# A fused two-layer block: first queries of layer 1 by token tile, and the fp8 row scales sent through device memory

## The diff under test

- VectorE normalizes tile 0 before it adds tile 1's residual. The first two head pairs of queries are computed tile by tile (128 columns each), tile 0's before tile 1 is normalized.
- The twelve scale columns and four down-scale columns lie in one tile `sc8` (128 x 16). One turn on TensorE, one copy on ScalarE, a store to device memory, and three loads that give each partition the same row replace the spreading matmuls and copies.
- The fp8 rounding on VectorE goes gate, up, down in place of down, gate, up; the scaling and the rounding of the down matrix stand behind the last normalized probabilities.

```diff
+SPLIT_QUERIES = 2
+SCALES8 = 2 * R1 + 2 * DC
...
+        sc8, sc8T = sb("sc8", [P, SCALES8]), sb("sc8T", [SCALES8, P])
+        ws8r, ws8u = sc8[:, 0:R1], sc8[:, R1:2 * R1]
+        wd8 = sc8[:, 2 * R1:].rearrange("p (n c) -> p n c", n=2)
...
+        lines = nc.dram_tensor("lines", (SCALES8, P), F32, kind="Internal").ap()
...
+                sp.wait_ge(sc8_turned, 1)
+                sp.dma_start(lines, sc8T[:, :]).then_inc(sc8_stored, 16)
+                sp.wait_ge(sc8_stored, 16)
+                row = lines.rearrange("r p -> (r p)").rearrange("(a n) -> a n", a=1)
+                sp.dma_start(wdrow[:, :, :].rearrange("p n d -> p (n d)"), row[:, 2 * R1 * P:].to_broadcast([P, 2 * D])).then_inc(wdrow_ready, 16)
+                for n in range(2):
+                    sp.dma_start(wrow[:, n, :], row[:, R1 * P * n:R1 * P * n + I1].to_broadcast([P, I1])).then_inc(wrow_ready, 16)
...
 # VectorE, order
                 quantized_turned0()
+                ln_norm(2, 0, X1)
                 add_feed_forward0(1)
                 ln_stats(2, 1, X1)
-                for t in tiles:
-                    ln_norm(2, t, X1)
+                ln_norm(2, 1, X1)
...
                     if g == 1:
-                        exponent(2)
+                        rounding_power(0)
                     if g == 2:
-                        exponent(0)
-                        rounding_power(0)
+                        exponent(1)
+                        rounding_power(1)
                     if g == 3:
-                        take_power(0)
-                        exponent(1)
+                        take_power(1)
                     for t in tiles:
                         normalized1(t, g)
                     if g == 0:
+                        exponent(0)
+                    if g == 1:
+                        add_power(0)
+                        take_power(0)
+                    if g == 2:
+                        add_power(1)
+                    if g == 3:
                         down_scaled8()
-                    if g == 1:
+                        exponent(2)
                         rounding_power(2)
                         add_power(2)
                         take_power(2)
-                    if g == 2:
-                        add_power(0)
-                    if g == 3:
-                        rounding_power(1)
-                        add_power(1)
-                        take_power(1)
...
 # ScalarE
-                def down_scales8():
-                    act.wait_ge(wdrow_made, 1)
-                    s.activation(flat(wdrow[:, :, :]), bank(7), ACT.Copy).then_inc(wdrow_ready, 1)
+                def scales_turned8():
+                    act.wait_ge(sc8_made, 1)
+                    s.activation(sc8T[:, :], bank(7)[0:SCALES8, 0:P], ACT.Copy).then_inc(sc8_turned, 1)
-                def rows8(n):
-                    act.wait_ge(wrow_made, n + 1)
-                    s.activation(halves(wrow[:, n, :]), banks(WROW_BANK, 2, 0, HALF1), ACT.Copy).then_inc(wrow_ready, 1)
...
                     if n == 2:
-                        exps1(0, 0)
-                        down_scales8()
-                        exps1(1, 0)
-                    if n == 3:
-                        rows8(0)
+                        for t in tiles:
+                            exps1(t, 0)
                     if n == 4:
+                        scales_turned8()
                         exps1(0, 1)
                         for t in tiles:
                             probabilities_turned1(t, 0)
-                        rows8(1)
                         exps1(1, 1)
...
 # TensorE
+                def queries_of1(t):
+                    pe.wait_ge(xnT_ready, TILES * 2 + t + 1)
+                    for n in range(SPLIT_QUERIES):
+                        for i in range(2):
+                            h = 2 * n + i
+                            for c in range(DC):
+                                last = mm(bank(n % 2)[:, D * i + P * t:D * i + P * (t + 1)], Wq1[:, c, HD1 * h:HD1 * (h + 1)], xnT[:, c, t, :],
+                                          start=(c == 0), stop=(c == DC - 1))
+                        if t == TILES - 1:
+                            last.then_inc(q1_made, 1)
...
+                def turn_scales8():
+                    pe.wait_ge(wd8_ready, 1)
+                    pe.wait_ge(wi8_ready, 2)
+                    turn(bank(7)[0:SCALES8, 0:P], sc8[:, :], ident[:, :]).then_inc(sc8_made, 1)
...
+                turn_normed(2, 0, bank(4)[:, 0:D])
+                pe.wait_ge(wq1_loaded, 16)
+                pe.wait_ge(x2_ready, 1)
+                queries_of1(0)
                 pe.wait_ge(x2_ready, TILES)
-                for t in tiles:
-                    turn_normed(2, t, bank(5 - t)[:, 0:D])
-                pe.wait_ge(wq1_loaded, 16)
-                pe.wait_ge(xnT_ready, TILES * 3)
+                turn_normed(2, 1, bank(5)[:, 0:D])
+                queries_of1(1)
                 pe.wait_ge(mask_ready, 1)
                 pe.wait_ge(v1_ready, 4)
                 for n in range(H1 // 2):
-                    queries1(n)
+                    if n >= SPLIT_QUERIES:
+                        queries1(n)
                     if n == 1:
                         turn_down8()
                     if n == 2:
                         for t in tiles:
                             scores1(t, 0)
-                        spread_down8()
-                    if n == 3:
-
-                        pe.wait_ge(wdrow_ready, 1)
-                        spread8(0)
                     if n == 4:
                         for t in tiles:
                             scores1(t, 1)
+                        turn_scales8()
                         for t in tiles:
                             turn_probabilities1(t, 0)
-
-                        pe.wait_ge(wrow_ready, 1)
-                        spread8(1)
```

More of the change, by code:

```diff
@@ L80 @@
 HALF1 = I1 // 2
-WROW_BANK = 6
+SCALES8 = 2 * R1 + 2 * DC
 WT8_BANKS = (2, 3)
@@ L159, in program @@
         ws8, wi8 = sb("ws8", [P, 2, R1]), sb("wi8", [P, 2, R1])
-        wd8 = sb("wd8", [P, 2, DC])
-        ws8u = sb("ws8u", [P, R1])
+        sc8, sc8T = sb("sc8", [P, SCALES8]), sb("sc8T", [SCALES8, P])
+        ws8r, ws8u = sc8[:, 0:R1], sc8[:, R1:2 * R1]
+        wd8 = sc8[:, 2 * R1:].rearrange("p (n c) -> p n c", n=2)
         wrow = sb("wrow", [P, 2, I1])
@@ L288, in program @@
             sem(n) for n in ("oh_ready", "wd_sel", "cnt8_made", "none_ready", "sel8_ready", "cnt82_made", "cnt82_ready", "ohc_ready", "wdp_made", "wdp_ready"))
[L289 to L292, removed]
+        colmax_ready, wdT_made, wd8_ready, wdrow_ready, sc8_made, sc8_turned, sc8_stored = (
+            sem(n) for n in ("colmax_ready", "wdT_made", "wd8_ready", "wdrow_ready", "sc8_made", "sc8_turned", "sc8_stored"))
+        wT8_made, wT8_ready, wrow_ready = (
+            sem(n) for n in ("wT8_made", "wT8_ready", "wrow_ready"))
         q1_ready, q1T_made, q1T_ready, sx_ready, gate1_made, up1_made, g1_ready, silu1_ready, u1_ready, t1_ready = (
@@ L649, in scales8 @@
                     link(v.tensor_reduce(ws8[:, n, :], W8[n][:, :, :], AXX, ALU.max, apply_absolute_value=True))
-                    link(v.tensor_scalar(ws8[:, n, :], ws8[:, n, :], 1.0 / FP8_MAX, None, ALU.mult))
+                    w = (ws8r, ws8[:, 1, :])[n]
+                    link(v.tensor_scalar(w, ws8[:, n, :], 1.0 / FP8_MAX, None, ALU.mult))
                     if n == 1:
                         dve.wait_ge(cnt82_ready, 1)
-                        v.scalar_tensor_tensor(ws8u[:, :], cnt82[:, :], 1.0, ws8[:, 1, :], ALU.min, ALU.mult)
-                    v.reciprocal(wi8[:, n, :], ws8[:, n, :]).then_inc(wi8_ready, 1)
+                        v.scalar_tensor_tensor(ws8u, cnt82[:, :], 1.0, w, ALU.min, ALU.mult)
+                    v.reciprocal(wi8[:, n, :], w).then_inc(wi8_ready, 1)
                 def down_scaled8():
-                    dve.wait_ge(wdrow_ready, 1)
+                    dve.wait_ge(wdrow_ready, 16)
                     link(v.tensor_tensor(W8[2][:, :, :], W8[2][:, :, :], wdrow[:, 1, :].unsqueeze(1).to_broadcast([P, R1, D]), ALU.mult))
@@ L710, in gate1 @@
                     dve.wait_ge(gate1_made, t + 1)
-                    dve.wait_ge(wrow_ready, 1)
+                    dve.wait_ge(wrow_ready, 32)
                     v.scalar_tensor_tensor(halves(g1[:, t, :]), banks(4 * t, 2, 0, HALF1), sx[:, t:t + 1], halves(wrow[:, 0, :]),
@@ L716, in up1 @@
                     dve.wait_ge(up1_made, t + 1)
-                    dve.wait_ge(wrow_ready, 2)
+                    dve.wait_ge(wrow_ready, 32)
                     v.scalar_tensor_tensor(halves(u1[:, t, :]), banks(4 * t + 2, 2, 0, HALF1), sx[:, t:t + 1], halves(wrow[:, 1, :]),
@@ L1041, in turned8 @@
                     s.activation(WT8[:, n, c, :], bank(WT8_BANKS[c])[:, 0:HALF1].bitcast(BF16), ACT.Copy).then_inc(wT8_ready, 1)
-                def rows8(n):
-                    act.wait_ge(wrow_made, n + 1)
```

(20 more changed lines are left out.)

## The computation

```python
x = x + _L0_xattn_ref(_layernorm(x), ctx, pos, pos, ...)
x = x + _L0_ffn_ref(_layernorm(x), ...)
x = x + _L1_xattn_ref(_layernorm(x), ctx, mask, Wq, Wk, Wv, Wo)     # q = text @ Wq, softmax(q k), @ v, @ Wo
x = x + _L1_ffn_ref(_layernorm(x), w_gate, w_up, w_down, up_idx, down_idx)

def _qlinear(qx, scale_x, scale, W, idx, out_idx=None):
    Wr = W[:, idx]
    w_scale = jnp.max(jnp.abs(Wr), axis=1, keepdims=True) / FP8_MAX
    qw = _fp8(Wr / w_scale)
    y = qx * scale_x @ (qw * w_scale).T * scale
```

## Where the time went without the edit

| what | before |
|---|---|
| time, median of 3 | 168.67 us |
| time of the profiled execution | 168.75 us |
| span of its slowest core | 167.0 us (all: 163.4 to 167.0) |
| TensorE busy | 145.3 us, 87% |
| VectorE busy | 130.8 us, 78% |
| ScalarE busy | 95.9 us, 57% |
| GpSimd busy | 58.0 us, 35% |
| chain that ended last | PE 48%, DVE 31%, ACT 12% |
| granted clock, 80 to 90 us | 0.83 of full speed |
| granted clock, 90 to 110 us | 1.00 |
| DMA share, 60 to 160 us | 0.00 to 0.01 |

### One profiled run, no edit

One profiled execution on the slowest core, in us unless ns is written; L12 is line 12 of the kernel. 1 busy time (PEld: TensorE's weight loads), 2 busy tenths in 40 slices (PEclk: granted clock), 3 DMA queues, 4 the chain that ended last, 5 costly groups with the idle time before them and its releaser, 6 DMA issues.

```text
span 167.0 us, 2973 instructions; the slowest of 8 cores (163.4 to 167.0 us)
## 1 busy us (share of the span) xinstructions
PE 145.3 (87%) x1127; PEld 109.1 (65%) x1127; DVE 130.8 (78%) x268; ACT 95.9 (57%) x214; POOL 58.0 (35%) x61
## 2 busy tenths in 40 slices
PE   5897497998798979998589999999999999979782
PEld 2474375655487737754358999998778788727441
DVE  7868879898857995889595599599999445699962
ACT  3677767676655665368352475927598631816520
POOL 8470039999803399000006056000000000213650
PEclk9999969999879999999978999998999998899999
DMA  4698999800799500000000000000000000000000
GB/s 126 137 207 307 296 295 283 237 25 6 230 269 321 190 6 0 0 0 0 0 4 0 0 2 0 4 0 0 0 2 4 0 0 0 0 0 4 0 30 33
DMA packets 8784, 12.58 MB, mean 75 GB/s; under 512 B 770, under 2 KB 7618, under 8 KB 8514
## 3 DMA queue, kind: packets, MB, share of 16 engines
q1 hardware_dynamic: 8354, 12.00, 24.8%
q10 hardware_dynamic: 416, 0.39, 0.7%
HBM read 12.13 MB, written 0.26 MB: 74 GB/s over the span
## 4 chain that ended last, share of the span: by engine, by line
PE 48%; DVE 31%; ACT 12%; issue 4%; DMA 2%; POOL 1%; POOLq 1%; ACTq 0%; DVEq 0%
PE psum L1392 7%; PE psum L1315 4%; PE psum L1354 4%; ACT work L1004 4%; PE psum L1214 3%; PE psum L1385 2%; PE psum L1302 2%; PE psum L1341 2%; DMA X<-in_x 2%; PE psum L1281 2%; DVE work L634 2%; DVE nmax L625 2%; ACT work L1012 1%; PE psum L1261 1%; PE psum L1269 1%
## 5 line engine op out<-in xcount | busy, mean ns | idle before, releaser
L1354 PE MATMUL psum<-xnT,Wq 128*128 128x256 f32 x64 | 17.1, 419 | 0.5 <-ACT xnT L902 0.5
L392 POOL TENSOR_SCALAR turned<-small,idxf 128x768 bf16<-128x768 f32 x6 | 13.1, 2202 | 11.7 <-DVE heads L505 11.7
L1399 PE MATMUL psum<-warm,onesb 128*128 128x512 bf16 x55 | 15.4, 420 | 1.7 <-POOL eps L360 1.7
L427 POOL TENSOR_TENSOR ternary<-ternary 128x704 f32<-128x704 f32 x1 | 1.7, 1672 | 42.1 <-DVE ternary L718 42.1
L1004 ACT ACTIVATE work<-psum,nmax 128x128 f32<-128x128 f32 x32 | 11.4, 382 | 8.1 <-DVE nmax L626 8.1
L1392 PE MATMUL psum<-heads,ternary 128*128 128x256 f32 x64 | 15.7, 395 | 0.0
L898 ACT ACT_TABLE_LOAD x11 | 14.1, 1283 | 2.0 <-issue 1.8
L1354 PEld LDWEIGHTS psum<-xnT,Wq 128*128 128x128 f32 x64 | 13.1, 212 | 2.6 <-issue 0.7
L1392 PEld LDWEIGHTS psum<-heads,ternary 128*128 128x128 f32 x64 | 12.3, 197 | 1.6
L1399 PEld LDWEIGHTS psum<-warm,onesb 128*128 128x128 bf16 x55 | 5.3, 105 | 8.1 <-issue 2.5
L518 DVE TENSOR_REDUCE nmax<-psum 128x8 bf16<-128x1024 f32 x8 | 9.8, 1221 | 1.0 <-PE psum L1228 0.9
(11 more groups left out here) (243 smaller groups left out, 373.2 us busy)
## 6 DMA issues: line engine op xcount, KB each, us to landing
Wq<-in_Wq SPq DMA_DIRECT2D x1, 2048.0 KB, 11.6
heads<-in_Wo SPq DMA_DIRECT2D x1, 2048.0 KB, 16.5
ternary<-in_Wg0T SPq DMA_DIRECT2D x1, 1024.0 KB, 7.9
ternary<-in_Wu0T SPq DMA_DIRECT2D x1, 1024.0 KB, 10.6
ternary<-in_Wd0T SPq DMA_DIRECT2D x1, 1024.0 KB, 14.6
Wg<-in_Wg SPq DMA_DIRECT2D x1, 640.0 KB, 10.7
Wu<-in_Wu SPq DMA_DIRECT2D x1, 640.0 KB, 11.0
Wd<-in_Wd1T SPq DMA_DIRECT2D x1, 640.0 KB, 8.4
```

The costliest lines, as they stand in the source:

```text
L392: p.tensor_scalar(OH[:, r, :], iota[:, :], idxf[:, DC + r:DC + r + 1], None, ALU.is_equal).then_inc(oh_ready, 1)
L1354: last = mm(bank(n % 2)[:, D * i:D * (i + 1)], Wq1[:, c, HD1 * h:HD1 * (h + 1)], xnT[:, c, :, :].rearrange("p t n -> p (t n)"), start=(c = ...
L1399: mm(bank(b), onesb[:, :], warm[:, :], start=True, stop=True)
```

## Measured

Faster: a run takes 3.3% less time than it did.

| what | before | after |
|---|---|---|
| time, median of 4 | 168.59 us | 163.0 us (162.79 to 163.31) |
| ratio, 95% interval | | 0.967 (0.964 to 0.970) |
| time of the profiled execution | 168.75 us | 162.79 us |
| span of its slowest core | 167.0 us | 161.1 us |
| last down projection of layer 0 to first scores, slowest core | 11.44 us | 8.39 us |

The kernel is 5.6 us faster. The last three rows come from the starts of three groups of instructions in the timelines and from the end of the span: the last down projection's matmuls, the mask row's matmul that opens the first scores, and VectorE's addition of the attention output. Only starts and distances within a core can be compared, since each core begins its own clock. Called here the entry, the stretch and the tail, they show 3.05 us, 2.51 us and 0.57 us.

What follows compares the result with a forecast made beforehand. TensorE was taken to set the pace where the change acts, VectorE close behind; 168.7 us less 2.2 us at the entry and 2.5 us for the spreading gave 164.0 us, with 162.0 to 166.4 us to hold 8 times in 10.

Steps and rivals of the forecast that it cites:

- The pace: Where the change acts, TensorE sets the pace, busy 9 tenths in nearly every slice from 85 to 140 us, VectorE close.
- The entry, up to the first scores: First two head pairs' queries by tile: about 4.4 us, half in the wait for tile 1, ending about 2.2 us earlier.
- the lowered clock: At the entry, the first two head pairs' 5.38 us run partly at a lowered clock, 0.83 granted from 80 to 90 us.
- The stretch behind the first scores: Spreading's weight loads, 4.3 us, leave TensorE against one turn of about 0.2 us; 2.5 of 4.1 us counted.
- the loops through VectorE: Scores, maxima, exponentials and normalized probabilities loop through VectorE, whose work up to the last probabilities shrinks only about 1 us.
- three ScalarE copies: With the spreading of the scales gone, ScalarE also loses three copies; no size given.
- What was forecast to be hidden: About 2.9 us more VectorE work behind the last probabilities fits its 4.21 us wait; the device memory trip costs nothing.
- The way to the slower side: Split queries wholly at the low clock, VectorE's longer list passing its wait, residual delayed: about 169.8 us; chance of slower 0.05.

Runs made afterwards that it cites:

- the kernel with the split entry alone: Kernel before with only the first queries by token tile and tile 0's earlier normalization: 180.19 us against 182.81 on the first chip, 166.08 against 168.62 on the second.

## Review

### Why the prediction was right, and which terms were off

The main cause of the measured 5.6 us: TensorE starts layer 1's scores 3.05 us earlier, because it computes the first token tile's queries while the second tile is normalized, and because its clock no longer falls behind that idle time. With that part alone put into the kernel before, the time from the last down projection of layer 0 to the first scores fell from 11.44 to 8.38 us and nothing behind it changed (43.3 us to the attention residual in both); with that part alone left out of the kernel after, 166.13 us were measured against 163.0.

**The pace: right in part.** The prediction had TensorE set the pace, from its busy share, with VectorE close behind. TensorE was indeed busy 33.87 of the 34.54 us from the first scores to the last normalized probabilities. But of the chain of waits that ended last, only 5.7 us lay on TensorE there, 17.7 us on VectorE and 10.0 us on ScalarE; the 8.8 us behind it were TensorE's. The two were nearly level: 2.8 us taken off VectorE gave 0.99 us, and 4.1 us taken off TensorE gave 0.75 us. In the kernel after, four cores were granted 0.81 of the clock from 96 to 108 us and took no longer from the first scores to the residual than the four at 1.00 (40.7 to 40.8 us), so there TensorE no longer sets the pace.

**The entry, up to the first scores: right in its mechanism, mis-sized.** For computing the first two head pairs by token tile the prediction took 2.2 us; the time to the first scores fell by 3.06 us. The 32 matmul records of 128 columns took 4.07 us (forecast 4.4) and half of them did hide in the wait. From its own terms, 5.38 us less the 2.2 us that stay visible, 3.2 us would have followed; the 2.2 us are what is hidden, and not what is saved. The prediction named the lowered clock but gave it no term. Filling the idle time of the kernel before with eight dummy matmuls shows its size: the first two head pairs went from 5.38 to 3.69 us and the time to the first scores from 11.44 to 9.75 us, so 1.69 us are clock and 1.37 us overlap.

**The stretch behind the first scores: its sum came out by luck, its attribution was wrong.** From the first scores to the attention residual the prediction counted 2.5 us, all of it for the 4.1 us of spreading matmuls that leave TensorE, cut down by the loops through VectorE, whose work up to the last probabilities was to shrink by about 1 us. That term was wrong by the prediction's own account, which put about 2.9 us of this work behind the last probabilities: VectorE's busy time up to them fell from 29.94 to 27.85 us. The time from the first scores to the residual fell by 2.51 us, but the new order of VectorE's rounding gave 0.99 us of it (measured with the first queries by token tile and the new order, the spreading matmuls kept: 42.28 us, against 43.27 with the queries by token tile alone). Sending the scales through device memory in place of the spreading gave only 1.53 us (40.76 against 42.28). By the chain of waits, half of that was not TensorE's at all: it was ScalarE's 0.76 us copy of the scales, which had stood between two batches of exponentials. The prediction noted three ScalarE copies and gave them nothing. No kernel removed the copy or the spreading alone.

**What was forecast to be hidden was hidden.** VectorE had 2.8 us more to do behind the last normalized probabilities and its wait for the attention output shrank from 4.21 to 1.85 us. The down scales landed about 18 us before their first use. The way to the slower side, the queries by token tile running wholly at the low clock and VectorE's longer list passing its wait, didn't come: the queries ran at 1.00 throughout, and 1.85 us of the wait were left.

The sum was 164.0 us, the time 163.0 us; the entry's missing 0.9 us is most of the difference.

### What to carry to other kernels

Two token tiles that pass through a normalization one after the other leave TensorE idle; let the first tile's matmuls start at once, even as smaller ones, and price the clock with the gap: here the gap of 1.84 us cost 1.69 us more in slow matmuls behind it. A busy share of 98% doesn't say that an engine sets the pace; the chain of waits does. To size a part that leaves an engine in a stretch where two engines are nearly equal, follow the chain past it to what stands next, and look for what sits between two batches of the chain's work on a third engine: by the chain, a copy of 0.76 us between exponentials counted in full here, and 4.1 us of matmuls for about as much. A layout change that is needed late can go through device memory: here the loads landed 18 us before their first use, and no wait named them.

### What the runs showed of the hardware

- A float32 matmul shows as two records. Sixteen records of 128 columns took 2.02 us and sixteen of 256 columns 3.69 us at the full clock (0.126 and 0.231 us each), so computing two head pairs by token tile cost 0.38 us of TensorE time (4.07 against 3.69 us).
- A store of 8 KB to device memory landed 1.4 us after its issue, and the loads that read it back 128 times over (256 and 352 KB) in 3.3 and 4.2 us. The Trainium skill ("DMA: Bandwidth & Descriptors", Anatomy of one DMA — SWDGE (gpsimd) path) puts the fixed part of a DMA issued by GpSimd at about 2.0 us. The store and the loads here went out from SyncE, so no run here tests that figure.
- TensorE's gap of 1.84 us, with partly filled time behind it, lowered the clock on seven of eight cores and left it at 1.00 on the eighth (11.25 to 12.45 us and 9.75 us from the last down projection to the first scores, in one execution).
- The granted clock can fall to 0.81 for a part of a kernel: in the kernel after it did so on the four cores of the first die from 96 to 108 us, and it cost nothing there (40.7 to 40.8 us from the first scores to the residual on all eight cores).
- One chip granted 0.80 to 0.83 on most cores for every kernel. From the view of cores, for the kernel with the split entry alone:

```profile
core 0: 178.1 us, clock 0.806
...
core 6: 161.7 us, clock 0.979
```

  From the first scores to the attention residual the slowed cores took 49.7 us and the others 43.27 us. The Trainium skill ("TensorE: Matmul & The Clock Gate", Seeing it yourself) tells of a peak-current limiter that takes a whole die to 13/16 of the clock, 0.81. The level agrees: the slowed cores were granted 0.81 from 80 to 160 us. But here two cores of the second die kept a mean of 0.979 (1.00 from 80 to 160 us) while its other two fell to 0.85 (0.81).
